# Windowed attention on one core: values for two heads as stationary operand, gelu of two steps together, fewer transfers, and one side of two of the four turned-weight copies moved to VectorE

## The chip, the cores and the metric

The kernel runs on one core of one Trainium2 chip. The metric is the device time of one execution in microseconds (us); less is better. The engines are TensorE (PE; its weight loads are shown as PEld), VectorE (DVE), ScalarE (ACT), GpSimd (POOL) and SyncE (SP), which here only issues DMAs.

## What is computed

`x` holds 8192 images of 9 x 9 pixels and 64 channels, in fp32. The layer is residual: `x + conv(group_norm(x))`. Cut to what matters:

```python
x = group_norm(x)                                   # 32 groups of 2 channels
qkv = einsum('bhwc,oc->bhwo', x, w_qkv)             # 4 heads of 16
win = qkv at 4 x 4 windows of 3 x 3 pixels, stride 2
attn = softmax(q @ k.T * 16 ** -0.5 + bias)         # 9 x 9 per window and head
out = attn @ v
canvas = scatter-add of the windows back to 9 x 9
h1 = gelu(layer_norm(canvas @ w1.T + b1) * ln_g + ln_b)   # 32 channels
return x_in + h1 @ w2.T + b2
```

## The kernel before

A step is 16 images; there are 512 steps. Each engine runs one hand-written instruction list per iteration (`iteration(i, par)`, `par` being the parity of the iteration), and all engines keep to each other by semaphores alone. The stages of a step are spread over iterations by lags: group norm in iteration 0, projections one later (`LAG_PROJ`), scores and softmax two later (`LAG_SCORE`), attention times values three later (`LAG_AV`), canvas and hidden layer five later, output six later (`LAG_OUT`). So one iteration works on seven steps at once, and its length is the price of a step. Everything below sits in this loop (`whole`), which the hardware repeats with two iterations in its body.

A step is cut in two halves `j` (8 images) and, for the attention times values, four quarters `r` (0 to 3; quarter `r` belongs to half `r // 2`). The order within an iteration is written out by hand for each engine:

- **PE** goes through `r` = 0 to 3. With even `r`: `turn_w(r)` (L711, transposes of the softmax weights into the PSUM bank TB), `scores(j)` (L690, L698), `turn_x(j)` (L656), `project_v(j)` (L683), with `r` = 0 also `hidden` (L732, L736), then `attend(r)` (L723). With odd `r`: `project_q(j)` (L668), `turn_w(r)`, `pair_groups(j)` (L662), `output(j)` (L764), `variance` or `spread_rstd` (L744, L751), `project_k(j)` (L673), `attend(r)`.
- **ACT** copies from PSUM: `copy_w(r)` (L408, the turned weights, two instructions of 64 partitions, one for each side `g`), `copy_av(r)` (L416), `copy_q(j)` (L382), `copy_k(j)` (L398), `copy_v(j)` (L391). It does `exponential(j)` (L402) and `gelu` (L444), each with a table load in front, widens the layer norm's factor (`widen_rstd`, L438) and issues four DMAs of `put_o` (L425).
- **DVE** does `shift(j)` (L562, L567: maximum and subtraction ahead of the exponential, out of the scores in PSUM), `group_stats`, `group_var`, `normalise(j)`, `invert(j)` (L574, L577: sum and reciprocal behind the exponential), `widen_v` (L591), `scale_hid` (L599) and `add_y`.
- **POOL** does the reciprocal roots, `weigh(j)` (L339) and adds a bias to the residual.
- **SP** issues 25 DMAs an iteration. `mask_k(j)` (L255) waits for `copy_k(j)` and puts the keys of each head into `kmask`, which `scores(j)` of the next iteration reads. `put_v`, `get_v` take the values through DRAM, `get_o` (L286) brings the attention's output back as a canvas.

In `attend`, both operands are block diagonal. The stationary operand holds the values of four heads in 64 columns, and the moving one has 36 columns:

```python
ins = nc.tensor.matmul(
    ps[64 * e:64 * e + 64, to:to + 36], vd[r // 2][:, at:at + C],
    view(turned[r], 0, P, ((k * 4 + a) * 2 + e) * 18, (NT, 2), (TCOLS, 2), (1, NT)),
    start=True, stop=True)
```

The zeros of `turned` are written once; `copy_w` writes only the blocks.

## Time and profile before

| | |
|---|---|
| Time, median of 3 runs | 9493.82 us (9487.66 to 9530.99) |
| The profiled execution: its time, its span | 9501.18 us, 9499.4 us |
| Busy share PE, PEld, DVE, ACT, POOL | 98%, 80%, 85%, 80%, 51% |
| Mean granted clock of TensorE | 0.998 |
| DMA | 1744.91 MB, mean 184 GB/s, 4215498 packets |

The share of busy time says how much of the span an engine had work in flight. The slices of the page are alike from end to end, so one iteration out of the middle of the timeline stands for all. What an engine's time is worth has to be read from the order in which the waits end.

### The profile page before, as it was taken

What the parts mean: (1) busy time and instruction counts of PE and PEld (TensorE: products, weight loads), DVE (VectorE), ACT (ScalarE), POOL (GpSimd) and SP (SyncE); (2) the same over time, 40 slices, a digit from 0 to 9 for tenths busy, and PEclk for the clock granted to TensorE, in tenths of its full rate; (3) what the DMA queues carried; (4) which work ended last, traced back from release to release, by engine and by line L of the source; (5) the groups of instructions that cost most, each with busy time, mean ns of one, the idle gap of its engine ahead of it and who ended that gap; (6) DMA issues with size and microseconds to landing.
All of it is one profiled execution on the core that took longest, in us unless ns stands there. A gap on an engine that the chain in (4) does not pass through costs nothing.

```text
span 9499.4 us, 484917 instructions
## 1 busy us (share of the span) xinstructions
PE 9298.8 (98%) x190464; PEld 7580.1 (80%) x190464; DVE 8099.0 (85%) x28705; ACT 7560.7 (80%) x14330; POOL 4798.2 (51%) x4115
## 2 busy tenths in 40 slices
PE   8999999999999999999999999999999999999999
PEld 6888888888788878888888888888888888888887
DVE  7888888888888888888888888888888888888887
ACT  6888888888788887888888888788888877878887
POOL 4555555555555545555555555555555555555554
PEclk9999999999999999999999999999999999999999
DMA  5777777777777777777777777777777777777776
GB/s 149 185 185 184 185 186 185 186 185 186 184 185 186 184 184 185 185 185 185 185 186 185 184 185 184 185 186 186 185 185 186 186 184 184 184 184 186 185 185 170
DMA packets 4215498, 1744.91 MB, mean 184 GB/s; under 512 B 3403680, under 2 KB 4149792, under 8 KB 4215456
## 3 DMA queue, kind: packets, MB, share of 16 engines
q1 hardware_dynamic: 3003040, 1442.21, 59.2%
q10 hardware_dynamic: 1212416, 302.12, 14.8%
q8 instruction: 29, 0.48, 0.0%
q14 instruction: 13, 0.11, 0.0%
HBM read 894.05 MB, written 660.60 MB: 164 GB/s over the span
## 4 chain that ended last, share of the span: by engine, by line
PE 50%; SPq 33%; DMA 10%; issue 5%; ACT 1%; DVE 0%; POOL 0%; POOLq 0%; ACTq 0%; DVEq 0%
SPq L255 10%; DMA kmask<-knat 10%; PE ps L723 10%; SPq L277 9%; PE ps L698 6%; PE ps L683 5%; PE ps L668 5%; PE ps L711 5%; PE ps L673 4%; PE ps L736 4%; PE ps L764 4%; PE ps L656 3%; SPq L265 2%; PE ps L744 2%; SPq L247 2%
## 5 line engine op out<-in xcount | busy, mean ns | idle before, releaser
L331 POOL TENSOR_TENSOR gn_rstd<-gn_var,minus_half 128x4 f32<-128x4 f32 x1024 | 1034.7, 1010 | 3990.2 <-DVE gn_var L546 3990.2
L723 PEld LDWEIGHTS ps<-turned,vd 128*64 128x64 f32 x65536 | 2080.0, 138 | 594.4 <-ACT turned L408 517.2
L723 PE MATMUL ps<-turned,vd 128*64 128x36 f32 x65536 | 2287.2, 227 | 1.8 <-ACT turned L408 1.8
L408 ACT ACTIVATE turned<-ps 64x288 f32<-64x288 f32 x4096 | 1719.2, 420 | 92.5 <-PE ps L711 46.2
L339 POOL TENSOR_TENSOR wgt<-prob,total 128x288 f32<-128x288 f32 x2048 | 1420.4, 715 | 666.8 <-DVE total L577 666.8
L591 DVE TENSOR_SCALAR vd<-vc,cst 128x512 f32<-128x512 f32 x4096 | 1696.8, 476 | 0.0
L382 ACT ACTIVATE qbd<-ps,cst 128x480 f32<-128x480 f32 x2048 | 1267.8, 674 | 195.9 <-PE ps L668 195.9
L698 PEld LDWEIGHTS ps<-kmask,qbd 128*32 128x32 f32 x65536 | 962.6, 109 | 500.7 <-DMA kmask<-knat 315.0
L554 DVE TENSOR_SCALAR xn<-ps,gn_mean,gn_rstd 128x90 f32<-128x90 f32 x4096 | 1219.3, 360 | 141.0 <-POOL gn_rstd L331 141.0
L711 PE MATMUL ps<-cst,wgt 128*128 128x128 f32 x8192 | 1297.4, 280 | 0.0
L698 PE MATMUL ps<-kmask,qbd 128*32 128x60 f32 x65536 | 1122.0, 220 | 146.5 <-DMA kmask<-knat 141.3
L355 POOL TENSOR_TENSOR xres<-xres,b_row 81x1024 f32<-81x1024 f32 x512 | 1209.9, 2363 | 5.1 <-DMA xres<-in_x 5.1
L711 PEld LDWEIGHTS ps<-cst,wgt 128*128 128x128 f32 x8192 | 948.4, 141 | 325.8 <-issue 165.0
L347 POOL TENSOR_TENSOR ln_rstd<-ln_var,minus_half 108x12 f32<-108x12 f32 x512 | 1161.0, 2268 | 29.9 <-DVE ln_var L581 29.9
L391 ACT ACTIVATE vnat<-ps 90x512 f32<-90x512 f32 x1024 | 606.9, 593 | 646.9 <-PE ps L683 633.9
L416 ACT ACTIVATE att<-ps 128x288 f32<-128x288 f32 x2048 | 829.5, 405 | 338.9 <-PE ps L723 330.8
L683 PE MATMUL ps<-wv_s,xn 128*90 128x128 f32 x8192 | 1073.8, 274 | 0.0
L574 DVE TENSOR_REDUCE total<-prob 128x64 f32<-128x576 f32 x1024 | 765.1, 747 | 292.1 <-ACT prob L402 292.1
L683 PEld LDWEIGHTS ps<-wv_s,xn 128*90 128x90 f32 x8192 | 916.1, 158 | 0.2
L668 PE MATMUL ps<-xn,wq_s 128*128 128x360 f32 x2048 | 894.5, 518 | 0.0
L567 DVE TENSOR_TENSOR prob<-ps,top 128x288 f32<-128x288 f32 x2048 | 841.5, 452 | 57.7
L444 ACT ACT_TABLE_LOAD x509 | 653.0, 1283 | 287.4 <-issue 287.4
(68 smaller groups left out, 14171.5 us busy)
## 6 DMA issues: line engine op xcount, KB each, us to landing
o_scr<-att ACTq DMA_DIRECT2D x2048, 144.0 KB, 3.6
canvas<-o_scr SPq DMA_DIRECT2D x512, 576.0 KB, 6.0
vc<-v_scr SPq DMA_DIRECT2D x4096, 60.0 KB, 2.2
v_scr<-vnat SPq DMA_DIRECT2D x1024, 180.0 KB, 3.4
kmask<-knat SPq DMA_DIRECT2D x4096, 45.0 KB, 4.1
xin<-in_x SPq DMA_DIRECT2D x512, 320.0 KB, 3.7
xres<-in_x SPq DMA_DIRECT2D x512, 320.0 KB, 3.2
out_y<-xres SPq DMA_DIRECT2D x512, 320.0 KB, 3.6
```

The costliest lines, as they stand in the source:

```text
L339: ins = nc.gpsimd.tensor_tensor(view(wgt[j], 0, P, w * PAIRS * P + 2 * w, (16, 32), (5, 3), (1, 3)), view(prob[j], 0, P, w * NT, (18, 32), ...
L347: nc.gpsimd.tensor_tensor(ln_rstd[0:PART, :], ln_var[0:PART, :], minus_half[0:PART, 0:PARTS * 4], ALU.pow).then_inc(ln_rstd_ready, 1)
L355: nc.gpsimd.tensor_tensor(xr, xr, view(b2_row, 0, PX, 0, (0, IMGS), (1, C)), ALU.add).then_inc(biased, 1)
L382: ins = nc.scalar.activation(view(qbd[j], 0, P, e * UNIT, (120, 8), (30, 4), (1, UNIT)), view(ps, 0, P, QK, (45, 8), (10, 4), (1, UNIT)), ...
L408: ins = nc.scalar.activation(view(turned[r], 64 * g, 64, g * NT, (TCOLS, 2), (2 * NT, 16), (1, NT)), view(ps, 64 * g, 64, TB, (144, 2), (N ...
L554: ins = nc.vector.tensor_scalar(view(xn[par], 0, P, n * GP, (45, 2), (5, 9), (1, 5)), view(ps, 0, P, XT + k * PX, (4, 2), (9, 9), (1, 5)), ...
L591: ins = nc.vector.tensor_scalar(view(vd[j], 0, P, h * HD, (8 * C, 4), (C, 8), (1, HD)), view(vc[q], 0, P, j * 8 * HD, (IMGS * HD, 4), (HD, ...
L668: nc.tensor.matmul(ps[:, QK:QK + QCOLS], wq_s[:, :], xn[1 - par][:, j * QCOLS:(j + 1) * QCOLS], start=True, stop=True).then_inc(q_done[j], 1)
L683: ins = nc.tensor.matmul(ps[0:GP, VY + k * P:VY + (k + 1) * P], xn[1 - par][:, at:at + GP], wv_s[:, :], start=True, stop=True)
L698: ins = nc.tensor.matmul(ps[32 * a:32 * a + 32, to:to + 60], qbd[j][:, at:at + 32], view(kmask[j], 0, P, k * GP + g * 45 + a * 10, (QCOLS, ...
L711: ins = nc.tensor.transpose(ps[:, to:to + P], wgt[r // 2][:, at:at + P], order[w])
L723: ins = nc.tensor.matmul(ps[64 * e:64 * e + 64, to:to + 36], vd[r // 2][:, at:at + C], view(turned[r], 0, P, ((k * 4 + a) * 2 + e) * 18, ( ...
```

## The change

The values of two heads, not four, form a stationary operand: 32 columns (`VPAIR`), and the moving operand has 72 columns. `copy_w(r)` has to place four blocks (two sides `g` by two pairs of heads `hp`), each 32 partitions by 288 elements. `shared(par, r)` is true for `r` = 0 and 2 in every iteration; there VectorE copies the two blocks of side 1 and ScalarE the two of side 0, else ScalarE copies all four. `widen_v` needs two instructions for two head columns, not four. `gelu` runs in even iterations only, for two steps. `widen_rstd` is on GpSimd. The values go to DRAM in one DMA (two before) and come back in four (eight before); two of the four DMAs of `put_o` are issued by SP, and on SP `mask_k(0)` stands ahead of `load_x` and `get_o`. On ScalarE `copy_k(0)` stands ahead of `exponential(0)`. `LAG_OUT` is 7. Not shown below: one memset and two DMAs that fill a row of padding once, the rearranged image order in `turn_x`, waits adapted to the double buffers, and `act_hid[q]` in `output`.

```diff
-    TCOLS = 288
+    VPAIR = 2 * HD
+    VROW = 2 * IMGS * HD
+    TCOLS = 576
-    LAG_PROJ, LAG_SCORE, LAG_AV, LAG_HID, LAG_OUT = 1, 2, 3, 5, 6
+    LAG_PROJ, LAG_SCORE, LAG_AV, LAG_HID, LAG_RES, LAG_OUT = 1, 2, 3, 5, 6, 7
+    FIRST = 8
...
-        vd = [sb(f"vd{n}", 32 * C) for n in range(2)]
+        vd = [sb(f"vd{n}", 32 * VPAIR) for n in range(2)]
-        att = sb("att", FEAT)
+        att = [sb(f"att{q}", FEAT) for q in range(2)]
-        hid_sc = sb("hid_sc", HCOLS)
-        act_hid = sb("act_hid", HCOLS)
+        hid_sc = [sb(f"hid_sc{q}", HCOLS) for q in range(2)]
+        act_hid = [sb(f"act_hid{q}", HCOLS) for q in range(2)]
...
+        def shared(par, r):
+
+            return r % 2 == 0
+
...
             def get_v(i, par):
                 q = (par - LAG_SCORE) % 2
                 put = landed(i, par, LAG_SCORE) if isinstance(i, int) else landed(i + 1024, par, LAG_SCORE) - 8192
                 after(sp, v_wide[1], steps(i, par, LAG_SCORE, 2))
-                for j in range(2):
-                    sp.wait_ge(v_put[j][q], put)
+                sp.wait_ge(v_put[q], put)
                 for g in range(2):
-                    for h in range(HEADS):
-                        src = bass.AP(v_scr[q], g * 45 * IMGS * C + h * IMGS * HD,
-                                      [[IMGS * C, UNIT], [10 * IMGS * C, 4], [1, IMGS * HD]])
-                        sp.dma_start(view(vc[q], g * 64 + h * HD, UNIT, 0, (IMGS * HD, 4), (1, IMGS * HD)),
+                    for hp in range(2):
+                        src = bass.AP(v_scr[q], (hp * (GP + 1) + g * 45) * VROW,
+                                      [[IMGS * HD, VPAIR], [10 * VROW, 4], [1, IMGS * HD]])
+                        sp.dma_start(view(vc[q], g * 64 + hp * VPAIR, VPAIR, 0, (IMGS * HD, 4), (1, IMGS * HD)),
                                      src).then_inc(v_in[g][q], 16)
+
+            def put_o(i, par, lag):
+                q = (par - lag) % 2
+
+                sp.wait_ge(av_copied[3], steps(i, par, lag))
+                for e in range(2):
+                    dst = bass.AP(o_scr[q], HALF + e * 64, [[NWIN, VPAIR], [VPAIR * NWIN, 2 * NT], [1, 64]])
+                    sp.dma_start(dst, view(att[q], 64 * e + 32, VPAIR, 0, (64, 2 * NT), (1, 64))).then_inc(o_put[1][q], 16)
 
...
+                if runs(i, par, LAG_AV + 1):
+                    put_o(i, par, LAG_AV + 1)
                 if runs(i, par, LAG_SCORE):
                     get_v(i, par)
-                if runs(i, par, LAG_HID):
-                    load_res(i, par, LAG_HID)
+                if runs(i, par, LAG_RES):
+                    load_res(i, par, LAG_RES)
                 if runs(i, par, LAG_PROJ):
-                    put_v(i, par, 0)
+                    mask_k(i, par, 0)
                 if runs(i, par, -1):
...
+                    put_v(i, par)
                     mask_k(i, par, 1)
...
                 for w in range(2):
-                    ins = nc.gpsimd.tensor_tensor(
-                        view(wgt[j], 0, P, w * PAIRS * P + 2 * w, (16, 32), (5, 3), (1, 3)),
-                        view(prob[j], 0, P, w * NT, (18, 32), (3, 3), (1, 3)),
-                        view(total[j], 0, P, w, (2, 32), (0, 3), (0, 3)), ALU.mult)
+                    for hh in range(2):
+                        ins = nc.gpsimd.tensor_tensor(
+                            view(wgt[j], 0, P, w * PAIRS * P + 4 * w + hh, (VPAIR, 16), (10, 3), (2, 3)),
+                            view(prob[j], 0, P, hh * 18 + w * NT, (36, 16), (3, 3), (1, 3)),
+                            view(total[j], 0, P, hh * 2 + w, (4, 16), (0, 3), (0, 3)), ALU.mult)
                 ins.then_inc(weighted[j], 1)
...
+            def widen_rstd(i, par):
+                pool.wait_ge(ln_rstd_ready, steps(i, par, LAG_HID))
+                after(pool, ln_spread, steps(i, par, LAG_HID, 1))
+                nc.gpsimd.tensor_tensor(view(ln_wide, 0, PART, 0, (HID, PARTS * 4), (1, HID)),
+                                        view(ln_rstd, 0, PART, 0, (1, PARTS * 4), (0, HID)),
+                                        view(nought, 0, PART, 0, (0, PARTS * 4), (0, HID)), ALU.add).then_inc(ln_wide_ready, 1)
+
...
             def copy_w(i, par, r):
+
                 act.wait_ge(w_turned[r], steps(i, par, LAG_AV))
                 after(act, av_done[r], steps(i, par, LAG_AV, 1))
-                for g in range(2):
-                    ins = nc.scalar.activation(view(turned[r], 64 * g, 64, g * NT, (TCOLS, 2), (2 * NT, 16), (1, NT)),
-                                               view(ps, 64 * g, 64, TB, (144, 2), (NT, 16), (1, NT)), ACT.Copy)
+                for g in range(1 if shared(par, r) else 2):
+                    for hp in range(2):
+                        at = 64 * g + 32 * hp
+                        ins = nc.scalar.activation(
+                            view(turned[r], at, 32, (2 * hp + g) * NT, (TCOLS, 2), (4 * NT, 16), (1, NT)),
+                            view(ps, at, 32, TB, (144, 2), (NT, 16), (1, NT)), ACT.Copy)
                 ins.then_inc(w_copied[r], 1)
 
             def copy_av(i, par, lag, r):
                 q = (par - lag) % 2
                 act.wait_ge(av_done[r], steps(i, par, lag))
-                after(act, o_put[r // 2][1 - q], landed(i, par, lag + 1, 2))
-                nc.scalar.activation(view(att, 0, P, r * 32, (NWIN, NT), (1, 32)),
-                                     view(ps, 0, P, OB, (1, NT), (NT, 32)), ACT.Copy).then_inc(av_copied[r], 1)
-
-            def put_o(i, par, lag, half):
+                if r == 0:
+                    for k in range(2):
+                        after(act, o_put[k][q], landed(i, par, lag + 2, 2))
+                nc.scalar.activation(view(att[q], 0, P, r * 16, (64, 2), (P, NT), (1, 16)),
+                                     view(ps, 0, P, OB, (144, 2), (1, NT), (NT, 16)), ACT.Copy).then_inc(av_copied[r], 1)
+
+            def put_o(i, par, lag, e):
                 q = (par - lag) % 2
 
-                act.wait_ge(av_copied[2 * half + 1], steps(i, par, lag))
-                for e in range(2):
-                    dst = bass.AP(o_scr[q], half * HALF + e * 64, [[NWIN, C], [C * NWIN, NT], [1, 64]])
-                    act.dma_start(dst, view(att, 64 * e, 64, half * 64, (NWIN, NT), (1, 64))).then_inc(o_put[half][q], 16)
+                act.wait_ge(av_copied[3], steps(i, par, lag))
+                dst = bass.AP(o_scr[q], e * 64, [[NWIN, VPAIR], [VPAIR * NWIN, 2 * NT], [1, 64]])
+                act.dma_start(dst, view(att[q], 64 * e, VPAIR, 0, (64, 2 * NT), (1, 64))).then_inc(o_put[0][q], 16)
 
...
-            def widen_rstd(i, par):
-                act.wait_ge(ln_rstd_ready, steps(i, par, LAG_HID))
-                after(act, ln_spread, steps(i, par, LAG_HID, 1))
-                nc.scalar.activation(view(ln_wide, 0, PART, 0, (HID, PARTS * 4), (1, HID)),
-                                     view(ln_rstd, 0, PART, 0, (1, PARTS * 4), (0, HID)), ACT.Copy).then_inc(ln_wide_ready, 1)
-
             def gelu(i, par):
-                act.wait_ge(ln_scaled, steps(i, par, LAG_OUT))
-                after(act, y_done[1], steps(i, par, LAG_OUT, 1))
-                nc.scalar.activation(act_hid[:, :], hid_sc[:, :], ACT.Gelu, bias=lnb[:, :],
-                                     scale=lng[:, :]).then_inc(gelu_done, 1)
+
+                act.wait_ge(ln_scaled, steps(i, par, LAG_OUT - 1))
+                after(act, y_done[1], steps(i, par, LAG_OUT + 1))
+                for lag in (LAG_OUT, LAG_OUT - 1):
+                    q = (par - lag) % 2
+                    if runs(i, par, lag):
+                        nc.scalar.activation(act_hid[q][:, :], hid_sc[q][:, :], ACT.Gelu, bias=lnb[:, :],
+                                             scale=lng[:, :]).then_inc(gelu_done, 1)
 
...
-                for h in range(HEADS):
-                    ins = nc.vector.tensor_scalar(view(vd[j], 0, P, h * HD, (8 * C, 4), (C, 8), (1, HD)),
+                for h in range(2):
+                    ins = nc.vector.tensor_scalar(view(vd[j], 0, P, h * HD, (8 * VPAIR, 4), (VPAIR, 8), (1, HD)),
                                                   view(vc[q], 0, P, j * 8 * HD, (IMGS * HD, 4), (HD, 8), (1, HD)),
                                                   head_mask[:, h:h + 1], None, ALU.mult)
...
+            def copy_w(i, par, r):
+                dve.wait_ge(w_turned[r], steps(i, par, LAG_AV))
+                after(dve, av_done[r], steps(i, par, LAG_AV, 1))
+                for hp in range(2):
+                    at = 64 + 32 * hp
+                    ins = nc.vector.tensor_copy(
+                        view(turned[r], at, 32, (2 * hp + 1) * NT, (TCOLS, 2), (4 * NT, 16), (1, NT)),
+                        view(ps, at, 32, TB, (144, 2), (NT, 16), (1, NT)))
+                ins.then_inc(w_copied_v[r], 1)
...
+                if runs(i, par, LAG_AV) and shared(par, 0):
+                    copy_w(i, par, 0)
...
                 if runs(i, par, LAG_SCORE):
                     invert(i, par, 0)
+                if runs(i, par, LAG_AV) and shared(par, 2):
+                    copy_w(i, par, 2)
+                if runs(i, par, LAG_SCORE):
                     shift(i, par, 1)
...
+            def copied(i, par, r, less):
+
+                after(pe, w_copied[r], steps(i, par, LAG_AV, less))
+                if less == 0 and shared(par, r):
+                    pe.wait_ge(w_copied_v[r], steps(i, par, LAG_AV))
+
...
             def attend(i, par, r):
-                pe.wait_ge(w_copied[r], steps(i, par, LAG_AV))
+                copied(i, par, r, 0)
                 pe.wait_ge(v_wide[r // 2], steps(i, par, LAG_AV))
                 after(pe, av_copied[(r - 1) % 4], steps(i, par, LAG_AV, 1 if r == 0 else 0))
-                for k in range(2):
-                    for a in range(4):
-                        for e in range(2):
-                            to = OB + (k * 4 + a) * 36
-                            at = (a * 8 + r % 2 * 4 + 2 * k + e) * C
+                for a in range(4):
+                    for e in range(2):
+                        for k in range(2):
+
+                            at = (a * 8 + r % 2 * 4 + 2 * k + e) * VPAIR
                             ins = nc.tensor.matmul(
-                                ps[64 * e:64 * e + 64, to:to + 36], vd[r // 2][:, at:at + C],
-                                view(turned[r], 0, P, ((k * 4 + a) * 2 + e) * 18, (NT, 2), (TCOLS, 2), (1, NT)),
+                                view(ps, 64 * e + 32 * k, VPAIR, OB + a * 36, (144, 2), (1, 36)), vd[r // 2][:, at:at + VPAIR],
+                                view(turned[r], 0, P, ((k * 4 + a) * 2 + e) * 36, (NT, 4), (TCOLS, 2), (1, NT)),
                                 start=True, stop=True)
                 ins.then_inc(av_done[r], 1)
```

On ScalarE, the first half of an odd iteration, from `copy_q(0)` to `exponential(0)`. Before:

```order
L382 ACTIVATE qbd<-ps,cst 128x32x15 [waits scored0,q_done0]
L382 ACTIVATE qbd<-ps,cst 128x32x15
L408 ACTIVATE turned<-ps 64x32x9 [waits av_done1,w_turned1]
L408 ACTIVATE turned<-ps 64x32x9
L402 ACT_TABLE_LOAD
L402 ACTIVATE prob<-prob 128x576 [waits shifted0]
L398 ACTIVATE knat<-ps 128x360 [waits k_in01,k_done0]
```

Now (`turned<-ps 32x32x9` is one block; L417 is `copy_q`, L447 `copy_w`, L434 `copy_k`, L438 the exponential):

```order
L417 ACTIVATE qbd<-ps,cst 128x32x15 [waits scored0,q_done0]
L417 ACTIVATE qbd<-ps,cst 128x32x15
L447 ACTIVATE turned<-ps 32x32x9 [waits av_done1,w_turned1]
L447 ACTIVATE turned<-ps 32x32x9 x3
L434 ACTIVATE knat<-ps 128x360 [waits k_in01,k_done0]
L438 ACTIVATE prob<-prob 128x576 [waits shifted0]
```

Four blocks of quarter 1 stand where two copies stood, the copy of the keys has moved ahead of the exponential, and the table load is gone (in an even iteration it is still there, between the keys and the exponential).

On VectorE, from `invert(0)` to `shift(1)`, in every iteration. Before:

```order
L574 TENSOR_REDUCE total<-prob 128x64 [waits exped0]
L577 RECIPROCAL total<-total 128x64 [waits summed0]
L562 TENSOR_REDUCE top<-ps 128x64 [waits scored1]
L567 TENSOR_TENSOR prob<-ps,top 128x32x9 [waits weighted1,maxed1]
L567 TENSOR_TENSOR prob<-ps,top 128x32x9
```

Now (L639 is VectorE's `copy_w`):

```order
L639 COPY turned<-ps 32x32x9 [waits av_done2,w_turned2]
L639 COPY turned<-ps 32x32x9
L600 TENSOR_REDUCE top<-ps 128x64 [waits scored1]
L605 TENSOR_TENSOR prob<-ps,top 128x32x9 [waits weighted1,maxed1]
L605 TENSOR_TENSOR prob<-ps,top 128x32x9
L565 BN_STATS gn_st<-ps 128x6 [waits x_turned1]
L565 BN_STATS gn_st<-ps 128x6 x3
```

The two copies of quarter 2 have come between the reciprocal of half 0 and the maximum of half 1; nothing else in this place has moved.

## Rows read from the trace of the kernel before

**Rows 1.** The page: busy time by engine; the chain that ended last, by engine.

```profile
PE 9298.8 (98%) x190464; PEld 7580.1 (80%) x190464; DVE 8099.0 (85%) x28705; ACT 7560.7 (80%) x14330; POOL 4798.2 (51%) x4115
...
PE 50%; SPq 33%; DMA 10%; issue 5%; ACT 1%; DVE 0%; POOL 0%; POOLq 0%; ACTq 0%; DVEq 0%
```

**Rows 2.** The bias matmul of the hidden layer (one in every iteration), all of them.

```profile
L732 PE MATMUL ps<-ones,b_parts x512: 302/303/455, 91.8 to 9481.3; 96*128 96x324 bf16 x171
```

**Rows 3.** Timeline of PE, one iteration: start us, us, engine, line, operation, out<-in, count.

```profile
5023.06 0.66 PE L711 MATMUL ps<-cst,wgt 128*128 128x128 f32 x4
...
5024.27 1.09 PE L698 MATMUL ps<-kmask,qbd 128*32 128x60 f32 x64 [0.33 <-DMA kmask<-knat]
...
5028.85 0.87 PE L668 MATMUL ps<-xn,wq_s 128*128 128x360 f32 x2
...
5032.19 1.13 PE L723 MATMUL ps<-turned,vd 128*64 128x36 f32 x32
...
5040.46 1.13 PE L723 MATMUL ps<-turned,vd 128*64 128x36 f32 x32
5041.52 0.66 PE L711 MATMUL ps<-cst,wgt 128*128 128x128 f32 x4
```

**Rows 4.** Timeline of ACT in the same iteration.

```profile
5029.76 1.24 ACT L382 ACTIVATE qbd<-ps,cst 128x480 f32<-128x480 f32 x2 [0.38 <-PE ps L668]
5030.88 0.84 ACT L408 ACTIVATE turned<-ps 64x288 f32<-64x288 f32 x2
5031.74 1.28 ACT L402 ACT_TABLE_LOAD   x1
5033.03 0.69 ACT L402 ACTIVATE prob<-prob 128x576 f32<-128x576 f32 x1
5033.74 0.47 ACT L398 ACTIVATE knat<-ps 128x360 f32<-128x360 f32 x1
...
5036.99 0.67 ACT L402 ACTIVATE prob<-prob 128x576 f32<-128x576 f32 x1
5037.56 0.51 ACT L438 ACTIVATE ln_wide<-ln_rstd 108x384 f32<-108x384 f32 x1
5037.97 0.39 ACT L416 ACTIVATE att<-ps 128x288 f32<-128x288 f32 x1
5038.36 1.24 ACT L382 ACTIVATE qbd<-ps,cst 128x480 f32<-128x480 f32 x2
5039.47 0.85 ACT L408 ACTIVATE turned<-ps 64x288 f32<-64x288 f32 x2
```

**Rows 5.** Timeline of DVE in the same iteration.

```profile
5033.75 0.75 DVE L574 TENSOR_REDUCE total<-prob 128x64 f32<-128x576 f32 x1 [0.55 <-ACT prob L402]
5034.54 0.55 DVE L577 RECIPROCAL total<-total 128x64 f32<-128x64 f32 x1
5035.21 0.76 DVE L562 TENSOR_REDUCE top<-ps 128x64 f32<-128x576 f32 x1
5036.00 0.82 DVE L567 TENSOR_TENSOR prob<-ps,top 128x288 f32<-128x288 f32 x2
```

**Rows 6.** Groups by line and form: busy us, mean ns | idle before, releaser.

```profile
L339 POOL TENSOR_TENSOR wgt<-prob,total 128x288 f32<-128x288 f32 x2048 | 1420.4, 715 | 666.8 <-DVE total L577 666.8
...
L444 ACT ACT_TABLE_LOAD x509 | 653.0, 1283 | 287.4 <-issue 287.4
...
L444 ACT ACTIVATE act_hid<-hid_sc,lnb,lng 128x324 f32<-128x324 f32 x512 | 336.8, 658 | 11.2 <-DVE hid_sc L599 2.8 <-issue 1.4
...
L542 DVE COPY gn_mean<-ps 128x4 f32<-128x4 f32 x1024 | 157.7, 154 | 0.0
...
L599 DVE TENSOR_TENSOR hid_sc<-hid,ps 128x324 f32<-128x324 f32 x512 | 244.8, 478 | 4.8 <-PE ps L751 4.8
```

**Rows 7.** Waits: who waited for whom, us in total, times, longest.

```profile
PE ps L698 <- DMA kmask<-knat: 141.3, 283, 1.2
```

**Rows 8.** Waits of the SP queue.

```profile
SPq L255 <- ACT knat L398: 491.2, 507, 2.9
```

More of the change, by code:

```diff
@@ L67, in build_windowed_attention @@
         kmask = [sb(f"kmask{j}", HEADS * QCOLS) for j in range(2)]
-        vnat = [sb(f"vnat{j}", 8 * C) for j in range(2)]
+        vnat = [sb(f"vnat{q}", IMGS * C) for q in range(2)]
         vc = [sb(f"vc{q}", 4 * IMGS * HD) for q in range(2)]
-        vd = [sb(f"vd{n}", 32 * C) for n in range(2)]
+        vd = [sb(f"vd{n}", 32 * VPAIR) for n in range(2)]
         prob = [sb(f"prob{j}", ECOLS) for j in range(2)]
@@ L127, in build_windowed_attention @@
         k_in = [[sem(f"k_in{j}{q}") for q in range(2)] for j in range(2)]
-        v_put = [[sem(f"v_put{j}{q}") for q in range(2)] for j in range(2)]
+        v_put = [sem(f"v_put{q}") for q in range(2)]
         v_in = [[sem(f"v_in{g}{q}") for q in range(2)] for g in range(2)]
@@ L156, in build_windowed_attention @@
         w_copied = [sem(f"w_copied{r}") for r in range(4)]
+        w_copied_v = [sem(f"w_copied_v{r}") for r in range(4)]
         av_done = [sem(f"av_done{r}") for r in range(4)]
@@ L197, in runs @@
             return not isinstance(i, int) or 0 <= i + par - lag < NSTEP
+        def shared(par, r):
+            return r % 2 == 0
         def whole(eng, iteration):
-            for i in range(0, LAG_OUT, 2):
+            for i in range(0, FIRST, 2):
                 iteration(i, 0)
                 iteration(i, 1)
-            with eng.Fori(LAG_OUT, NSTEP - 2, 2) as i:
+            with eng.Fori(FIRST, NSTEP - 2, 2) as i:
                 iteration(i, 0)
@@ L299, in iteration @@
                 if runs(i, par, LAG_PROJ):
-                    mask_k(i, par, 0)
-                    put_v(i, par, 1)
+                    put_v(i, par)
                     mask_k(i, par, 1)
@@ L304, in iteration @@
                     store(i, par, LAG_OUT)
+            sp.wait_ge(zeroed, 14)
+            for q in range(2):
+                sp.dma_start(bass.AP(v_scr[q], GP * VROW, [[(GP + 1) * VROW, 2], [1, VROW]]),
+                             view(vc[q], 0, 2, 0, (1, VROW))).then_inc(v_pad, 16)
             load_x(0, 0, 0)
+            sp.wait_ge(v_pad, 32)
             whole(sp, iteration)
@@ L361, in iteration @@
                     pixel_rstd(i, par)
+                    widen_rstd(i, par)
                 if runs(i, par, LAG_SCORE):
                     weigh(i, par, 0)
-                if runs(i, par, LAG_HID):
+                if runs(i, par, LAG_RES):
                     add_b2(i, par)
@@ L389, in copy_v @@
                 act.wait_ge(v_done[j], steps(i, par, LAG_PROJ))
[L390 to L391 removed]
+                if j == 0:
+                    after(act, v_put[q], landed(i, par, LAG_PROJ + 2))
+                nc.scalar.activation(view(vnat[q], 0, GP, j * 8 * HD, (HD, 8), (IMGS * HD, HEADS), (1, HD)),
                                      view(ps, 0, GP, VY, (C, 8), (HD, HEADS), (1, HD)), ACT.Copy).then_inc(v_copied[j], 1)
@@ L452, in iteration @@
                 if runs(i, par, LAG_AV + 1):
-                    put_o(i, par, LAG_AV + 1, 1)
-                if runs(i, par, LAG_OUT):
+                    put_o(i, par, LAG_AV + 1, 0)
+                if par == 0 and (runs(i, par, LAG_OUT) or runs(i, par, LAG_OUT - 1)):
                     gelu(i, par)
@@ L457, in iteration @@
                     copy_v(i, par, 0)
+                if runs(i, par, LAG_AV + 1):
+                    put_o(i, par, LAG_AV + 1, 1)
                 if runs(i, par, LAG_HID):
@@ L465, in iteration @@
                     copy_w(i, par, 1)
+                if runs(i, par, LAG_PROJ):
+                    copy_k(i, par, 0)
                 if runs(i, par, LAG_SCORE):
                     exponential(i, par, 0)
-                if runs(i, par, LAG_PROJ):
-                    copy_k(i, par, 0)
                 if runs(i, par, LAG_AV):
@@ L477, in iteration @@
                     exponential(i, par, 1)
-                if runs(i, par, LAG_HID):
-                    widen_rstd(i, par)
                 if runs(i, par, LAG_AV):
@@ L850 @@
         consts.append(row[:, None] == np.array(first)[None, :])
-    consts.append(row[:, None] // 16 % 4 == np.arange(4)[None, :])
+    consts.append(row[:, None] % 2 == np.arange(2)[None, :])
     consts = np.concatenate(consts, axis=1)
```

46 lines of the change are left out of this document (24 added, 22 removed).

## The prediction

> **What bounds the kernel now.** First the page. PE is busy for 98% of the span and the SP queue holds 33% of the chain that ended last [rows 1], so a quick reading names these two as the bound and expects a gain from shorter matmuls and fewer DMAs. A busy share is no path, though, so I went on to the timeline of one iteration and asked of each piece what it waits for. The unit is the iteration: the bias matmul L732 occurs once in each, from 91.8 to 9481.3 us, 511 intervals, so one takes (9481.3 - 91.8) / 511 = **18.38 us** [rows 2].
>
> In the iteration that starts at 5023.06 a loop goes once through three engines [rows 3 to 5]:
>
> 1. PE, from `turn_w(0)` at 5023.06 to the end of `project_q(0)`, 5028.85 + 0.87 = 5029.72: 6.66 us. In it PE stands 0.33 us for `kmask` ahead of the scores.
> 2. ACT, until `exponential(0)` ends at 5033.72: 4.00. `copy_q(0)` 1.12 from start to start, `copy_w(1)` 0.86, table load 1.29, exponential 0.69, and 0.04 of start.
> 3. DVE, until `exponential(1)` can start at 5036.99: 3.27. Sum and reciprocal end at 5035.09, then 0.12 of waiting, then maximum and subtraction until 5036.82.
> 4. ACT, until `copy_w(3)` ends at 5040.32: 3.33. Exponential 0.57, `widen_rstd` 0.41, `copy_av(2)` 0.39, `copy_q(1)` 1.11, `copy_w(3)` 0.85.
> 5. PE: `attend(3)` starts 0.14 later and the next `turn_w(0)` at 5041.52: 1.20.
>
> The five make 18.46, the length of this iteration. PE never stands long in it, and yet ACT and DVE are just as full: `attend(3)` starts 0.14 us behind the copy that it needs. So two things have nearly the same length, PE's own list and this loop; a change pays only if it shortens both.
>
> **The change, term by term.** All terms are per iteration and on the loop.
>
> - *Shorter matmuls.* `attend` sends 32 pieces in 1.06 us (5040.46 to 5041.52), `scores` with 32 columns of weights and four outputs side by side sends 64 in 1.09, so 17 ns each [rows 3]. The new `attend` has that shape with 72 instead of 60 moving columns. 32 x 17 ns = 0.55 us; between the same rows, 32 x 17 x 72/60 = 0.65 is the upper value for a piece that grows with its columns and 1.06 means no gain at all. I take 0.55, since halving the weight columns went with half the spacing in the rows. Two of the four stand on the loop: -0.51 x 2 = **-1.02**. The other two, `attend(1)` and `attend(2)`, lie beside ACT's and DVE's links and give nothing there.
> - *SP.* 22 DMAs for 25, and `mask_k(0)` ahead of `load_x` and `get_o`. SP's 33% of the chain reaches PE only through the wait for `kmask`, 141.3 us / 512 = 0.28 [rows 7]. I take all of it: **-0.28**. SP itself waits 491.2 us in total for `copy_k` [rows 8], so it has room. Its waits have moved: behind `copy_k(0)` now queue `load_x`, `get_o` and `put_v`; behind the last `copy_av`, everything. Both come early enough, since their readers (`turn_x`, `hidden`) stand in the next iteration.
> - *Quarter 1.* ACT places four blocks, not two. One instruction of 288 elements takes 0.42 on 64 partitions and 0.39 on 128 [rows 4]: the partitions don't matter, so 32 cost 0.42 too. 4 x 0.425 instead of 2: **+0.85**. `attend(1)` started at 5032.19 for a copy that ended at 5031.72; with 0.85 more ACT is what it waits for.
> - *Quarter 3.* The same, in link 4: **+0.85**.
> - *Keys ahead of the exponential.* `copy_k(0)` takes 0.47 [rows 4], less what neighbours overlap: **+0.40**.
> - *VectorE's copies.* Those of quarter 0 end before anything needs them (`attend(0)` comes over 4 us behind `turn_w(0)`). Those of quarter 2 stand between reciprocal and maximum, in link 3. No row shows such a copy. From below, two of 4 elements out of PSUM, 2 x 0.154; from above, two of 324 elements, 2 x 0.478 [rows 6]. I take the row nearest in size and source, L567, 288 elements from PSUM, 0.82 for two [rows 5]: **+0.82**. The wait of 0.12 goes: **-0.12**. The two instructions that `widen_v` loses twice lie at the end of DVE's list and beside `attend(0)`, off the loop: nothing.
> - *`widen_rstd` to GpSimd*: **-0.41** in link 4. GpSimd is busy 51% [rows 1] and its readers come late; `weigh` in four instructions of half the size costs about what two did (0.715 each) [rows 6]. Taken at nothing; if that cover were gone, the next late thing would be `normalise(1)`.
> - *Table loads.* In odd iterations the exponential needs none: **-1.29**. In even ones it stays, and a second gelu of 0.66 comes, less the mean 0.56 for which the load used to wait behind two DMA issues [rows 6]: **+0.10**.
>
> Here a rule of the Trainium skill speaks against my sum. The rows have the exponential start at 5033.03, 1.29 us behind the start of its load [rows 4]. The page "ScalarE: Activation LUTs", section "What ACT_TABLE_LOAD costs", puts a drain of about 1.38 us on top, 2.66 in all. By it an odd iteration would lose 2.66 and the mean would be 0.69 lower; the trace has no such gap, and the sum goes by 1.29.
>
> Odd: -1.02 - 0.28 + 0.85 + 0.85 + 0.40 + 0.82 - 0.12 - 0.41 - 1.29 = -0.20, so 18.18 us. Even: without the 1.29 and with 0.10, +1.19, so 19.57. PE, in order and waiting on the loop in each, cannot carry time from one to the next; the mean is 18.875, +0.495. Times 512: +253 us. One more iteration of lag and the padding: +8, a guess. The profiled execution took 9501.18, 7 us above the median of the runs, so **9501 + 261 - 7 = 9755 us**.
>
> **Rivals.**
>
> 1. *The block copies overlap (no change).* In link 4 the two parts of `copy_q(1)` span 1.24 but the next instruction starts after 1.11, so neighbours on ACT can overlap by about 0.1. If each of the four block copies did, two times three overlaps save 0.56: mean -0.065, 9469. Against it: `copy_w`'s own two take 0.84 to 0.85, twice the 0.42 of one, with no overlap [rows 4]. The same page and section of the Trainium skill says that back-to-back ACTIVATEs overlap by about 93 ns, which the row of `copy_w` does not show. Chance 0.13.
> 2. *Copies cheap on both engines (faster).* Place: `copy_w(1)`, `copy_w(3)` and VectorE's pair of quarter 2. With the overlap above and a pair at its lower bound of 0.31 the mean is 0.495 - 0.56 - 0.51 = -0.575: -294 + 8, **9208 us**. It decides once these copies come about 0.6 us an iteration cheaper than I priced them. For it: PE (98%) and SP get shorter, and either could have been the real bound; if the loop never bound, PE's 9298.8 / 512 = 18.2 us [rows 1] would fall by 2 at most. Against it: the 0.14 between `copy_w(3)` and `attend(3)`. The drain of the page above would land here too, at 9405. Chance 0.20 with everything of this sign.
> 3. *No shorter matmul (slower still).* The 72 columns stop the four outputs from running beside each other; at 0.65 each and a pair at 0.96 it is +0.34, 9929; with no gain at all and that pair, 10,350.
>
> **How the numbers follow.** A measurement of this kernel can tell about 0.5% (47 us) from no change. Slower by more: my forecast and rival 3, **0.67**. Within it: rival 1, **0.13**. Faster: rival 2, **0.20**. The likeliest case alone runs from 9600 to 9950. For 8 in 10 the range must reach over rivals 1 and 2: **9200 to 9950**, leaving out the cheapest part of rival 2 and the case without any gain on PE.
>
> **What would show it.** Odd iterations near 18.2 us and even ones near 19.6, over a pair 37.7. Four block copies in about 1.7 us, and `attend(1)`, `attend(3)` waiting for ACT with PE idle before them: PE's busy share falls to about 86%, (18.2 - 2.0) / 18.875. `attend` in 0.55. No wait for `kmask`. `exponential(1)` waiting for DVE behind its two copies of 0.4 each. I am wrong if PE's share stays at 95% or more, if the blocks start less than 0.35 apart, or if the two parities have the same length.

## The result, and the profile after

The changed kernel takes 9898.54 us (9897.81 to 9898.68, 3 runs) against 9493.82: 1.0415 times as long, interval 1.0374 to 1.0456. It is slower, as forecast, and inside the range of 9200 to 9950; the forecast of 9755 is 144 us short. One execution of the kernel "quarters 1 and 3, square from PSUM, keys behind", further below, had a granted clock of 0.75 where all others had 0.99 or more; its time and its profile are not used.

The page after, answering to [rows 1]: busy time by engine, the chain that ended last by engine and by line, and two groups (busy us, mean ns of one | idle before).

```profile
PE 8761.4 (89%) x190464; PEld 6681.0 (68%) x190464; DVE 8296.3 (84%) x28705; ACT 7467.5 (75%) x15358; POOL 5560.2 (56%) x6676
...
PE 35%; ACT 33%; DVE 17%; issue 15%; ACTq 0%; POOL 0%; DMA 0%; DVEq 0%; SPq 0%; POOLq 0%
ACT turned L447 15%; ACT qbd L417 10%; PE ps L784 7%; PE ps L797 6%; PE ps L753 5%; PE ps L738 5%; DVE prob L605 4%; PE ps L723 4%; DVE turned L639 4%; DVE top L600 4%; DVE total L612 4%; ACT prob L438 3%; PE ps L772 3%; ACT knat L434 2%; PE ps L711 2%
...
L447 ACT ACTIVATE turned<-ps 32x288 f32<-32x288 f32 x6144 | 2565.6, 418 | 168.2 <-PE ps L772 77.7
...
L639 DVE COPY turned<-ps 32x288 f32<-32x288 f32 x2048 | 942.1, 460 | 51.1 <-PE ps L772 4.9
```

No engine is full any more: PE falls from 98% to 89%, ACT from 80% to 75%. The chain has left the SP queue (33% before, 0% now), and its first line is L447, ScalarE's block copy in `copy_w`. Three engines at 75 to 89% with the chain divided among them: on this page, that is the mark of the loop.

The bias matmul, answering to [rows 2] (shortest/median/longest in ns, first and last start in us):

```profile
L793 PE MATMUL ps<-ones,b_parts x512: 298/303/476, 93.9 to 9873.4; 96*128 96x324 bf16 x171
```

The timelines of PE, ACT and DVE in the iteration that begins at 5016.22, answering to [rows 3 to 5] (start us, us, engine, line, operation, out<-in, count, idle before):

```profile
5016.22 0.65 PE L772 MATMUL ps<-cst,wgt 128*128 128x128 f32 x4
...
5017.02 1.09 PE L753 MATMUL ps<-kmask,qbd 128*32 128x60 f32 x64
5018.04 0.50 PE L711 MATMUL ps<-ident,xin 81*128 81x81 f32 x4
...
5020.69 0.72 PE L784 MATMUL ps<-turned,vd 128*32 128x72 f32 x32
5021.34 0.87 PE L723 MATMUL ps<-xn,wq_s 128*128 128x360 f32 x2
...
5025.20 0.72 PE L784 MATMUL ps<-turned,vd 128*32 128x72 f32 x32 [0.45 <-ACT turned L447]
...
5030.08 0.71 PE L784 MATMUL ps<-turned,vd 128*32 128x72 f32 x32 [1.02 <-issue]
...
5035.39 0.72 PE L784 MATMUL ps<-turned,vd 128*32 128x72 f32 x32 [0.65 <-ACT turned L447]
5036.04 0.66 PE L772 MATMUL ps<-cst,wgt 128*128 128x128 f32 x4
...
5022.33 1.24 ACT L417 ACTIVATE qbd<-ps,cst 128x480 f32<-128x480 f32 x2 [0.28 <-PE ps L723]
5023.46 1.69 ACT L447 ACTIVATE turned<-ps 32x288 f32<-32x288 f32 x4
5025.17 0.47 ACT L434 ACTIVATE knat<-ps 128x360 f32<-128x360 f32 x1
5025.66 1.28 ACT L438 ACT_TABLE_LOAD   x1
5026.96 0.69 ACT L438 ACTIVATE prob<-prob 128x576 f32<-128x576 f32 x1
...
5031.66 0.68 ACT L438 ACTIVATE prob<-prob 128x576 f32<-128x576 f32 x1 [1.97 <-DVE prob L605]
...
5033.64 1.69 ACT L447 ACTIVATE turned<-ps 32x288 f32<-32x288 f32 x4
...
5027.68 0.75 DVE L612 TENSOR_REDUCE total<-prob 128x64 f32<-128x576 f32 x1 [1.98 <-ACT prob L438]
5028.46 0.55 DVE L615 RECIPROCAL total<-total 128x64 f32<-128x64 f32 x1
5029.05 0.93 DVE L639 COPY turned<-ps 32x288 f32<-32x288 f32 x2
5030.01 0.76 DVE L600 TENSOR_REDUCE top<-ps 128x64 f32<-128x576 f32 x1
5030.80 0.82 DVE L605 TENSOR_TENSOR prob<-ps,top 128x288 f32<-128x288 f32 x2
```

One iteration takes (9873.4 - 93.9) / 511 = 19.14 us, 0.763 more than before; times 511 that is 390 of the 397 us between the two profiled executions (9501.18 and 9898.54). This one is an even iteration, 19.82 us from one `turn_w(0)` to the next; the odd one behind it takes 18.44. It reads as the loop that the prediction walks: `project_q(0)` ends at 5022.21, ACT runs without a gap to the end of `exponential(0)` at 5027.65, DVE to 5031.62, ACT from 5031.66 to the last block at 5035.33, and PE stands from there to `attend(3)`, 0.06 later. In this even iteration PE waits before three of its four `attend`s, for 0.45, 1.02 and 0.65 us, together 2.1 us, where [rows 3] show no wait ahead of an `attend`. The profile names no releaser for the 1.02; `attend(2)` starts 0.10 behind the end of VectorE's two copies (5029.05 + 0.93 = 5029.98). In the odd iteration behind it PE waits before two of the four, for 0.37 and 0.66. The wait for `kmask` is gone.

### The profile page after: what moved, and what is told of

It reads as the page before. It is cut to its first block, busy times and chain, and to the rows that moved or that the text cites. A ratio compares the mean times of both kernels' runs of the same rounds, so it can differ in the third digit from the quotient of the medians.

```text
span 9896.6 us, 485361 instructions
## 1 busy us (share of the span) xinstructions
PE 8761.4 (89%) x190464; PEld 6681.0 (68%) x190464; DVE 8296.3 (84%) x28705; ACT 7467.5 (75%) x15358; POOL 5560.2 (56%) x6676
## 4 chain that ended last, share of the span: by engine, by line
PE 35%; ACT 33%; DVE 17%; issue 15%; ACTq 0%; POOL 0%; DMA 0%; DVEq 0%; SPq 0%; POOLq 0%
ACT turned L447 15%; ACT qbd L417 10%; PE ps L784 7%; PE ps L797 6%; PE ps L753 5%; PE ps L738 5%; DVE prob L605 4%; PE ps L723 4%; DVE turned L639 4%; DVE top L600 4%; DVE total L612 4%; ACT prob L438 3%; PE ps L772 3%; ACT knat L434 2%; PE ps L711 2%
## 5 line engine op out<-in xcount | busy, mean ns | idle before, releaser
L447 ACT ACTIVATE turned<-ps 32x288 f32<-32x288 f32 x6144 | 2565.6, 418 | 168.2 <-PE ps L772 77.7
L784 PE MATMUL ps<-turned,vd 128*32 128x72 f32 x65536 | 1477.9, 230 | 811.7 <-ACT turned L447 550.8
L784 PEld LDWEIGHTS ps<-turned,vd 128*32 128x32 f32 x65536 | 1120.4, 109 | 1521.4 <-ACT turned L447 1138.2
L366 POOL TENSOR_TENSOR wgt<-prob,total 128x144 f32<-128x144 f32 x4096 | 1759.4, 463 | 520.3 <-DVE total L615 520.3
L417 ACT ACTIVATE qbd<-ps,cst 128x480 f32<-128x480 f32 x2048 | 1264.8, 674 | 118.1 <-PE ps L723 118.1
L438 ACT ACTIVATE prob<-prob 128x576 f32<-128x576 f32 x1024 | 698.6, 682 | 645.8 <-DVE prob L605 642.9
L639 DVE COPY turned<-ps 32x288 f32<-32x288 f32 x2048 | 942.1, 460 | 51.1 <-PE ps L772 4.9
L629 DVE TENSOR_SCALAR vd<-vc,cst 128x512 f32<-128x512 f32 x2048 | 886.5, 474 | 0.0
```

The source lines that it names most:

```text
L366: ins = nc.gpsimd.tensor_tensor(view(wgt[j], 0, P, w * PAIRS * P + 4 * w + hh, (VPAIR, 16), (10, 3), (2, 3)), view(prob[j], 0, P, hh * 18 ...
L417: ins = nc.scalar.activation(view(qbd[j], 0, P, e * UNIT, (120, 8), (30, 4), (1, UNIT)), view(ps, 0, P, QK, (45, 8), (10, 4), (1, UNIT)), ...
L447: ins = nc.scalar.activation(view(turned[r], at, 32, (2 * hp + g) * NT, (TCOLS, 2), (4 * NT, 16), (1, NT)), view(ps, at, 32, TB, (144, 2), ...
L639: ins = nc.vector.tensor_copy(view(turned[r], at, 32, (2 * hp + 1) * NT, (TCOLS, 2), (4 * NT, 16), (1, NT)), view(ps, at, 32, TB, (144, 2) ...
L784: ins = nc.tensor.matmul(view(ps, 64 * e + 32 * k, VPAIR, OB + a * 36, (144, 2), (1, 36)), vd[r // 2][:, at:at + VPAIR], view(turned[r], 0 ...
```

## The experiments

All are measured against the kernel before on the same chip, as ratios with 95% intervals. "This change" is the kernel whose profile stands above; the other kernels are it with one edit unless the text says otherwise.

| kernel | median us | ratio | interval |
|---|---|---|---|
| VectorE copies in quarter 0 alone | 9436.65 | 0.9936 | 0.9919 to 0.9952 |
| VectorE copies in quarters 1 and 3 | 9785.07 | 1.0304 | 1.0287 to 1.0321 |
| keys behind the exponential | 9674.27 | 1.0186 | 1.0169 to 1.0203 |
| no gelu | 9497.17 | 0.9990 | 0.9978 to 1.0002 |
| quarters 1 and 3, square from PSUM | 9228.91 | 0.9717 | 0.9695 to 0.9739 |
| this change, square from PSUM | 9880.63 | 1.0401 | 1.0378 to 1.0425 |
| kernel before, no gelu | 9578.14 | 1.0102 | 1.0050 to 1.0154 |
| mask moved back | 9896.23 | 1.0417 | 1.0393 to 1.0441 |
| quarters 1 and 3, square from PSUM, keys behind | 9088.77 | 0.9557 | 0.9537 to 0.9576 |
| half the moving columns | 9697.12 | 1.0198 | 1.0177 to 1.0220 |

**VectorE copies in quarter 0 alone.** Quarter 2 has four blocks on ScalarE instead of two on each.

```diff
-            return r % 2 == 0
+            return r == 0
```

> The change with VectorE copying only side 1 of quarter 0; the copies of quarter 2 are all ScalarE's. Loop theory (PE, ScalarE, VectorE, ScalarE, PE, one after the other): the 0.96 us between reciprocal and maximum leave the loop; the two more blocks on ScalarE (0.85 us) fall where it waits for VectorE anyway (0.54 us idle in an odd iteration, 1.97 in an even one, and 1.68 ahead of the copy of the values). Even iteration -0.96, odd one about -0.5, because the copy of the values stands ahead of the exponential: mean -0.75 us, about 9515 us. Rival, load theory (what ScalarE and VectorE have to do in sum sets the pace, wherever it stands): 0.93 less on one and 0.85 more on the other, no change, 9898 us.

462 us less than this change, 0.90 an iteration, though ScalarE now works more (84%). That is the loop, not the load. By parity the even iteration falls from 19.82 to 18.70 and the odd one from 18.44 to 17.86: 1.12 and 0.58, where the expectation had 0.96 and 0.5. So the pair between reciprocal and maximum costs in even iterations about what it lasts with the starts around it, and less in odd ones. The time came out 78 us below the 9515 expected. With that one pair moved the change is no longer slower.

**VectorE copies in quarters 1 and 3.** The copies go where ScalarE's four blocks stand in the loop, behind `group_var(0)` and `group_var(1)` on VectorE.

```diff
-            return r % 2 == 0
+            return r % 2 == 1
...
                 group_var(i, par, 0)
+                if runs(i, par, LAG_AV) and shared(par, 1):
+                    copy_w(i, par, 1)
```

(and the same with 3 behind `group_var(i, par, 1)`; the two of quarters 0 and 2 go.)

> The change with VectorE copying side 1 of quarters 1 and 3 (each behind the group variance of its half) in place of quarters 0 and 2. The amount of work on each engine is that of the change; only its place differs. Loop theory: 0.96 us leave between reciprocal and maximum, and two blocks each (0.85 us) leave both links of ScalarE; PE's list of some 16.5 us and VectorE's of 16.2 us are then next, so iterations of 17.0 to 17.6 us: 8800 to 9100 us. Load theory: no change, 9898 us.

Only 113 us less than this change. The expectation failed, and the timeline says where: GpSimd, then DVE, then PE.

```profile
5013.24 2.36 POOL L389 TENSOR_TENSOR xres<-xres,b_row 81x1024 f32<-81x1024 f32 x1
...
5014.31 0.16 DVE L578 TENSOR_TENSOR gn_dev<-gn_ag,ps 128x4 f32<-128x4 f32 x1 [0.48 <-PE ps L716]
5014.39 0.15 DVE L580 COPY gn_mean<-ps 128x4 f32<-128x4 f32 x1
5014.50 1.11 DVE L582 TENSOR_TENSOR gn_dev<-gn_dev 128x4 f32<-128x4 f32 x1
...
5015.85 0.93 DVE L639 COPY turned<-ps 32x288 f32<-32x288 f32 x2
...
5016.88 0.72 PE L783 MATMUL ps<-turned,vd 128*32 128x72 f32 x32 [0.95 <-issue]
```

The square L582 has four elements and should take 0.16 us; it takes 1.11 and ends at 5015.61, when GpSimd's `add_b2` ends (5013.24 + 2.36 = 5015.60). The two operations just ahead of it, inside the same GpSimd operation, take 0.16 and 0.15: they read PSUM, alone or with one operand from SBUF. The square reads two operands from SBUF. So `attend(3)`, the one of L783 here, waited for the copies, the copies for the square, and the square for an unrelated addition on GpSimd. The Trainium skill's page "SBUF — State Buffer", section "SBUF: two separate sides", describes this: a VectorE operation with two SBUF inputs and a GpSimd operation that reads SBUF exclude each other, and the later one is held until the other ends. These rows agree. To tell it from other causes, the square must read one operand from PSUM.

**Quarters 1 and 3, square from PSUM.** The deviation is also written to free columns of PSUM, and the square reads it from there.

```diff
+                nc.vector.tensor_tensor(ps[:, GN_AT + 8:GN_AT + 12], view(gn_ag, 0, P, 8 * j, (2, 4)), ps[:, GN_AT:GN_AT + 4],
+                                        ALU.subtract).then_inc(gn_dev_ready[j], 1)
...
-                nc.vector.tensor_tensor(gn_dev[:, at], gn_dev[:, at], gn_dev[:, at], ALU.mult)
+                nc.vector.tensor_tensor(gn_dev[:, at], ps[:, GN_AT + 8:GN_AT + 12], gn_dev[:, at], ALU.mult)
```

> Quarters 1 and 3 on VectorE again, and the square of 4 elements in the group variance reads one factor out of PSUM instead of both from SBUF (one more subtraction of 4 elements for it). In the run with quarters 1 and 3 this square took 1.11 to 1.59 us in half 1 and ended when GpSimd's bias addition ended; VectorE's copy of quarter 3 stood behind it. Collision theory (a VectorE operation with two inputs in SBUF waits for a running GpSimd operation): the square takes 0.16 again, the copy of quarter 3 comes 1.0 to 1.4 us earlier, the mean iteration falls by about 1.2 us: about 9170 us. Rival (the square waited for something else that ended at that moment, or the loop is closed elsewhere): 9785 us as without it.

The squares of the two kernels, by line and form (busy us, mean ns): first with both operands in SBUF, then with one in PSUM.

```profile
L582 DVE TENSOR_TENSOR gn_dev<-gn_dev 128x4 f32<-128x4 f32 x1024 | 766.3, 748 | 0.0
```

```profile
L584 DVE TENSOR_TENSOR gn_dev<-ps,gn_dev 128x4 f32<-128x4 f32 x1024 | 165.3, 161 | 0.0
```

And the busy times on the page of the second:

```profile
PE 8802.3 (95%) x190464; PEld 6717.4 (73%) x190464; DVE 8250.6 (89%) x29729; ACT 7411.6 (80%) x15358; POOL 5546.7 (60%) x6676
```

748 becomes 161 ns, and one instruction more for each square makes the kernel 556 us faster. Iterations are now 17.25 us (odd) and 18.45 (even). PE's 8802.3 / 512 = 17.19 us of work is the length of the odd ones: there PE's list is the bound. In the even ones PE still waits, longest ahead of `attend(2)`:

```profile
5015.81 0.72 PE L785 MATMUL ps<-turned,vd 128*32 128x72 f32 x32 [0.75 <-ACT turned L447]
```

**This change, square from PSUM.** The same edit where the square stands clear of GpSimd's work.

> The change itself with the same other form of the square. In the change's profile no square was held up (161 to 165 ns), so both theories expect next to nothing: two subtractions of about 0.1 us more on VectorE, not on the loop, 9890 to 9950 us. If it gets faster by more than 0.5%, the extra form does something else than avoid the collision.

18 us less than this change (0.2%), so the hold is no part of why this change is slower; its squares take 161 ns on average in the one form and 162 in the other. No row explains the 18 us.

**Keys behind the exponential.** `copy_k(0)` and `exponential(0)` change places on ScalarE.

```diff
-                copy_k(i, par, 0)
                 exponential(i, par, 0)
+                copy_k(i, par, 0)
```

> The change with the copy of the keys of half 0 behind the exponential again. Loop theory: -0.4 us (0.47 less an overlap) in every iteration, 9690 to 9710 us; the keys then come 0.6 us later on the SP queue, which waits for them or has room. Rival (ScalarE's order does not matter, only its sum): 9898 us.

224 us less, 0.44 an iteration: the term that I had at 0.40. The iterations are 18.06 (odd) and 19.34 (even), shorter by 0.38 and 0.48.

**No gelu.** `ACT.Gelu` becomes `ACT.Identity`, so the output lacks the gelu and ScalarE needs one table throughout.

> The change with the identity (same scale and bias) in place of gelu, so no table is ever loaded; the output lacks the gelu. Loop theory: an even iteration loses the load of 1.3 us ahead of the exponential and becomes as long as an odd one, 18.44 us; mean -0.69 us, about 9545 us. If the even iterations were long for another reason (two gelus in a row, the parity of the buffers), they stay longer than the odd ones.

The iterations' bias matmuls in that kernel:

```profile
5004.86 0.30 PE L793 MATMUL ps<-ones,b_parts 96*128 96x324 bf16 x1
...
5023.23 0.30 PE L793 MATMUL ps<-ones,b_parts 96*128 96x324 bf16 x1
...
5041.62 0.30 PE L793 MATMUL ps<-ones,b_parts 96*128 96x324 bf16 x1
...
5060.00 0.30 PE L793 MATMUL ps<-ones,b_parts 96*128 96x324 bf16 x1
```

18.37, 18.39, 18.38: the two parities have the same length, near the odd one's 18.44. So their difference of 1.38 us is the table load of 1.28 and what goes with it. ScalarE shows what that is. Keys and exponential in an even iteration of this kernel:

```profile
5047.52 0.47 ACT L434 ACTIVATE knat<-ps 128x360 f32<-128x360 f32 x1
5047.89 0.68 ACT L438 ACTIVATE prob<-prob 128x576 f32<-128x576 f32 x1
```

From the start of the keys to that of the exponential it is 0.37 us here and 1.79 with the load (5025.17 to 5026.96), so the load costs 1.42: its 1.28, the overlap of about 0.1 between the two neighbours that it parts, and the starts. 401 us / 512 = 0.78 an iteration; 1.42 in every second one accounts for 0.71, and the 0.07 left is not explained by a row. A drain as long as the load would have about doubled the 1.38.

**Kernel before, no gelu.** The same edit, and the same omission, in the kernel before.

> The kernel before with the identity in place of gelu: no table loads at all, 2.57 us less on ScalarE, 1.29 of them on the loop; the output lacks the gelu. If before the change PE's own list and the loop were of nearly the same length, PE's list of 18.2 us now holds alone: 9350 to 9470 us. If ScalarE was the bound of the kernel before, 1.29 x 512 = 660 us less: 8840 us.

Neither theory gave this. About 2.57 us of table loads leave each iteration (ACT falls to 67%) and the time does not fall; it is 1% longer. One of its iterations, from bias matmul to bias matmul, takes 18.06 us:

```profile
5031.56 0.30 PE L732 MATMUL ps<-ones,b_parts 96*128 96x324 bf16 x1
5049.62 0.30 PE L732 MATMUL ps<-ones,b_parts 96*128 96x324 bf16 x1
```

Between 4000 and 4800 us of the trace the shortest of 42 iterations takes 18.06 us in this kernel, and 18.06 in the kernel before as well. The loop became shorter and this floor did not move, so it is PE's own list (98% busy), and before the change it bound as well as the loop: a shorter loop alone brought nothing. What made the mean longer lies above the floor. The runs are far apart (9538.52 to 9632.92). The profiled one took 9542.74 us, 42 more than the profiled one before, and 38 of these are a longer wait for `kmask`, which was 141.3 us [rows 7]:

```profile
PE ps L698 <- DMA kmask<-knat: 178.8, 238, 2.4
```

Why that wait grew, and what made the other runs longer still, stays open.

**Mask moved back.** `mask_k(0)` stands behind `load_x` and `get_o` on SP again.

> The change with the masking of the keys of half 0 back behind the loads of x and of the canvas on the SP queue. With 22 DMAs an iteration and over 4 us of waiting, SP should deliver the keys in time in either order: no change, 9898 us. If the order was what took the wait for the keys from PE's list, it comes back: +0.28 us an iteration, 10040 us.

No difference (2 us). In this change the wait for `kmask` stays gone without the new place in the queue; the smaller number of DMAs and the longer iteration are not separated by this run. The kernel with quarters 1 and 3 and the square from PSUM has `mask_k(0)` ahead and 17.86 us an iteration, less than the 18.38 before, and PE never waits for `kmask` there, so the wait can go without a longer iteration too. Fewer DMAs would fit both kernels; no run shows it alone.

**Half the moving columns.** `attend` moves 36 columns instead of 72 and leaves half of the attention's output out; its PSUM bank is zeroed once.

```diff
-                                view(ps, 64 * e + 32 * k, VPAIR, OB + a * 36, (144, 2), (1, 36)), vd[r // 2][:, at:at + VPAIR],
-                                view(turned[r], 0, P, ((k * 4 + a) * 2 + e) * 36, (NT, 4), (TCOLS, 2), (1, NT)),
+                                view(ps, 64 * e + 32 * k, VPAIR, OB + a * 36, (144, 2), (1, 18)), vd[r // 2][:, at:at + VPAIR],
+                                view(turned[r], 0, P, ((k * 4 + a) * 2 + e) * 36, (NT, 2), (TCOLS, 2), (1, NT)),
```

> The change with 36 instead of 72 moving columns in each matmul of attend (half of the attention's output is left out, and its bank is zeroed once). Number of matmuls, weight loads, copies and waits as in the change, where 32 pieces take 0.65 us from start to start. If a piece's moving columns set the pace (72/60 of the 17 ns of the scores), the pieces fall to the pace of the weight load, 0.46 to 0.55 us for 32, and each iteration loses twice 0.1 to 0.2 us: 9700 to 9800 us. If the weight load or the switch between four outputs sets it, 0.65 us and 9898 us stay.

PE around `attend(0)` in that kernel:

```profile
5018.94 0.47 PE L785 MATMUL ps<-turned,vd 128*32 128x36 f32 x32
5019.34 0.87 PE L724 MATMUL ps<-xn,wq_s 128*128 128x360 f32 x2
```

32 pieces in 0.40 us, 12.5 ns each, against 0.65 us, 20.3 ns, with 72 columns. So the pace follows the moving columns and is no fixed cost per piece, though half the columns take more than half the time; and it is below the 0.46 us that I had expected of the weight loads' pace. 201 us less is 0.39 an iteration, where two `attend`s on the loop, each 0.25 shorter, make 0.50. The even iteration does lose 0.49 (19.82 to 19.33), the odd one only 0.33. At its end the hardware's loop returns to its start, and the next `turn_w(0)` comes 0.68 behind `attend(3)` instead of 0.40 (in this change 0.78 there instead of 0.65):

```profile
5031.90 0.47 PE L785 MATMUL ps<-turned,vd 128*32 128x36 f32 x32 [0.66 <-ACT turned L447]
5032.58 0.66 PE L773 MATMUL ps<-cst,wgt 128*128 128x128 f32 x4 [0.22 <-issue]
```

**Quarters 1 and 3, square from PSUM, keys behind.** The edits that paid, together; nothing of the computation is left out.

> Quarters 1 and 3 on VectorE, the square without two SBUF inputs, and the copy of the keys behind the exponential. In an even iteration of the run without this last edit ScalarE waits 0.34 us for PE's keys, copies them for 0.49, loads the table, and attend(2) then waits 0.75 us for ScalarE. Loop theory: even iterations lose 0.75 us, odd ones nothing, since there VectorE still normalises when the exponential ends; mean -0.37 us, about 9040 us. If the keys' later arrival on the SP queue matters now: no gain or a loss, 9230 us or more.

9088.77 us, 4.4% faster than the kernel before, and 49 us above the 9040 expected. No rows of this kernel are shown. The keys' 0.44 an iteration is worth 0.27 here ((9228.91 - 9088.77) / 512; 0.30 by the two ratios), where I had expected 0.37; half of it, 0.22, would be what is left if only the even iterations can get shorter, which I argue from PE's 17.19 and have not shown.

## Why the prediction was right, and what was mis-sized

- **The loop bounds, PE nearly so: right.** In this change time taken off the loop came back whole in the even iterations: 1.12 (VectorE's pair), 0.48 (keys), 0.49 (two `attend`s by 0.25), 1.44 (table load); in the odd ones 0.58, 0.38 and 0.33. The kernel before without its gelu shows the other half, PE's list with a floor of 18.06 us.
- **Shorter matmuls, -1.02: right in kind, too large.** I took 0.55 us for 32 pieces and named 0.65 as the upper value for pieces that grow with their columns; the rows show 5020.69 to 5021.34, 0.65. The step that failed is "halving the weight columns went with half the spacing": the pace that I carried over from `scores` belonged to 60 moving columns. It was also misread. The 1.09 us behind the 17 ns is how long the 64 pieces last to the end of the last one, while `attend`'s 1.06 ran from start to start; from start to start the 64 take 1.02 (5017.02 to 5018.04), 15.9 ns each. So 12.5, 15.9 and 20.3 ns go with 36, 60 and 72 columns, and the upper value, rightly read, is 32 x 15.9 x 72/60 = 0.61. That it hit 0.65 was luck. Twice 0.10 is 0.20 an iteration of the missing 0.27. The Trainium skill's page "TensorEngine Tiling (Array Packing)", section "Instruction Overhead", has a matmul of one column take as long as one of 60; these narrow fp32 tiles don't follow it, 36 columns being quicker than 60 (12.5 against 15.9 ns in pace).
- **VectorE's pair, +0.82 - 0.12: too small.** From the end of the reciprocal to the maximum there are now 1.00 us (5029.01 to 5030.01) instead of 0.12, so +0.88; the two take 0.93, near my upper bound of 0.96.
- **ScalarE's blocks, +0.85 twice: right.** Four take 1.69 and 1.69 us, one 418 ns, without overlap; rival 1 rested on an overlap.
- **Keys, +0.40:** 0.44 measured. It is 0.49 in even iterations, where the table load stands behind the keys and nothing overlaps (5025.17 to 5025.66), and less in odd ones. **Table load, -1.29 in odd ones:** the parities differ by 1.38; taken out of the even ones it is worth 1.42. **The second gelu, +0.10 in even ones:** not on the loop. Both gelus end before `project_q(0)`, for which ScalarE then waits 0.28 us (5022.33). **The wait for `kmask`, -0.28:** gone. **`widen_rstd`:** off ScalarE; on GpSimd, busy 56%, nothing waits for it in the loop.

Link by link, the even iteration measured against the terms: PE 5.99 for 5.87, ACT 5.44 for 5.25, DVE 4.01 for 3.97, ACT 3.67 for 3.77, PE 0.71 for 0.69. The sum is 19.82 for 19.55. The largest gap is the first ACT link, 0.19: 0.09 are the keys, and 0.08 that `copy_q(0)` starts 0.12 behind the end of `project_q(0)` and not 0.04, for which no row gives the reason. Part of what `attend` and the pair added came back at the starts: the second exponential comes 0.04 behind the subtraction instead of 0.17, and `attend(3)` 0.06 behind its copy instead of 0.14. Over 511 iterations the missing 0.268 (19.138 - 18.375 - 0.495) is 137 us; the guess of 8 for lag and padding holds (397 - 390 = 7). The other 7 of the 144 are those that I took off because the profiled execution before was slower than the median; the profiled one of this change is the median. Of the three signs by which I wanted to be wrong none came: PE 89%, blocks 0.42 apart, parities 1.38 apart. The 89% is above the 86% foreseen, though: PE's work fell by 1.05 us an iteration, not by 2.0.

Rival 2 fell with the copies' price. In rival 3 the case with 0.65 and a pair at 0.96 gave 9929, 31 us from the result; it was in effect what came, 0.65 by luck as said, while some starts and the gelu went the other way.

Where the gain went: PE's list became about 1 us an iteration shorter (9298.8 to 8761.4 us), and the 0.8 us of it that lie on the loop were outweighed, because the values' new form has its price as copies there, about 2.6 us (0.85, 0.85 and 0.88). The best kernel above has the same matmuls and the same number of copies, with VectorE's at other places.
